# Two-input cells of a convolution grid: one transfer for two planes, and copies one row pair further

### What does this kernel compute?

```python
for col in range(NUM_COLS):
    for row in range(NUM_ROWS):
        if col == 0:
            ins = [input_tensor] if row == 0 else [outs[row - 1][-1]]
        elif row == 0:
            ins = [outs[row][0], outs[row + 1][1]]
        elif row == NUM_ROWS - 1:
            ins = [outs[row][0], outs[row - 1][-1]]
        else:
            ins = [outs[row][0], outs[row + 1][1], outs[row - 1][-1]]
        outs[row] = _cell(W[col, row], b[col, row], ins)
return outs[-1][0]
```

### What does the change do?

For all six two-input cells there is one scheme. The two streams lie in lanes 0 to 63, high in plane 0 and low in plane 1, and come from `cell_out` by one transfer per piece, as for three inputs. DVE copies both planes one pair further into lanes 64 to 127, a copy and a signal for each plane. Then every product takes 128 lanes without a pair offset: three shifts of plane 0 with high weights, three with low weights, three of plane 1 with high weights, 9 in all, also for (1,0). PE waits for the first copy before the first product and for the second before plane 1. Two-input weight sets have half the loaded width and one low part instead of two. The copies overwrite a padding row that the one-input scheme of the second grid needs at zero, so DVE clears it after the last cell of the first grid.

```diff
-NOT_PACKED = [(1, 0), (3, 1), (3, 2)]
+NOT_PACKED = [(3, 1), (3, 2)]
...
     if how == TWO_PACKED:
-        return taps(4 * Q, 0, 0) + [(4 * Q, 1, 0, dx, TAPS + dx) for dx in range(3)]
+        return [(4 * Q, plane, 0, dx, first + dx) for plane, first in ((0, 0), (0, 3), (1, 0)) for dx in range(3)]
...
-    TWO_PACKED: (4 * Q, TAPS, [(slice(2 * Q * off, 2 * Q * off + 2 * Q), slice(off, TAPS, 2), slice(TAPS, TAPS + 3))
-                               for off in range(2)]),
+    TWO_PACKED: (4 * Q, 3, [(slice(0, 4 * Q), slice(0, 3), slice(3, 6))]),
...
-                together = len(streams_in(tc, tr)) == 3
+                together = len(streams_in(tc, tr)) > 1
...
-        pack_no = {st: n + 1 for n, st in enumerate(late)}
+        pack_no = {}
+        for n, st in enumerate(late):
+            pack_no[st] = (pack_no[late[n - 1]] if n else 0) + (2 if len(streams_in(*SETS[st[1]][1:])) == 2 else 1)
...
+                    if k == 0 and n == 0 and scheme_of(SETS[i]) == TWO_PACKED:
+                        pe.wait_ge(packed, pack_no[st] - 1)
                     if k == 0 and st in pack_no and plane == 1 and steps[n - 1][1] != 1:
                         pe.wait_ge(packed, pack_no[st])
...
-                        for off in range(2):
-                            last = dve.tensor_copy(to[2 * Q * off:2 * Q * off + 2 * Q, :, 1, 0:PAIRS],
-                                                   to[0:2 * Q, :, 0, off:off + PAIRS])
-                        last.then_inc(packed, 1)
+                        for plane in range(2):
+                            dve.tensor_copy(to[2 * Q:4 * Q, :, plane, 0:PAIRS],
+                                            to[0:2 * Q, :, plane, 1:STORED]).then_inc(packed, 1)
...
+                if last_cell and i < N_GRID:
+                    for r in (0, ROWS - 1):
+                        dve.memset(inp[b][r][2 * Q:3 * Q, :, 0, 0, :], 0.0)
```

More of the change, by code:

```diff
@@ L104, in target @@
     return {RIGHT: (c + 1, r), UP: (c + 1, r - 1), DOWN: (c, r + 1)}[stream]
-ONE, TWO, TWO_PACKED, THREE, THREE_PACKED = range(5)
+ONE, TWO_PACKED, THREE, THREE_PACKED = range(4)
 def scheme(c, r):
     plain = (c, r) in NOT_PACKED
-    return {1: ONE, 2: TWO if plain else TWO_PACKED, 3: THREE if plain else THREE_PACKED}[len(streams_in(c, r))]
+    return {1: ONE, 2: TWO_PACKED, 3: THREE if plain else THREE_PACKED}[len(streams_in(c, r))]
 def places(c, r, stream):
@@ L127, in places @@
         return [(0, 0, 0), (1, 1, 0), (0, 2, 0)]
-    if len(ins) == 2:
-        return [(0, i, 0), (1, 2 + i, 0)]
     return [(0, i, 0), (1, i, 1)]
@@ L140, in products @@
         return taps(3 * Q, 0, 0)
-    if how == TWO:
-        return taps(4 * Q, 0, 0) + taps(2 * Q, 0, TAPS)
     if how == TWO_PACKED:
-        return taps(4 * Q, 0, 0) + [(4 * Q, 1, 0, dx, TAPS + dx) for dx in range(3)]
+        return [(4 * Q, plane, 0, dx, first + dx) for plane, first in ((0, 0), (0, 3), (1, 0)) for dx in range(3)]
     if how == THREE:
@@ L153 @@
     ONE: (3 * Q, TAPS, [(slice(2 * Q, 3 * Q), slice(0, TAPS), slice(0, TAPS))]),
-    TWO: (4 * Q, TAPS, [(slice(0, 2 * Q), slice(0, TAPS), slice(TAPS, 2 * TAPS))]),
-    TWO_PACKED: (4 * Q, TAPS, [(slice(2 * Q * off, 2 * Q * off + 2 * Q), slice(off, TAPS, 2), slice(TAPS, TAPS + 3))
-                               for off in range(2)]),
+    TWO_PACKED: (4 * Q, 3, [(slice(0, 4 * Q), slice(0, 3), slice(3, 6))]),
     THREE: (3 * Q, TAPS, [(slice(0, 3 * Q), slice(0, TAPS), slice(TAPS, 2 * TAPS))]),
@@ L1001, in weight_set @@
         return np.concatenate([a, b, c], axis=1)
-    return np.concatenate([v] * {ONE: 3, TWO: 2, TWO_PACKED: 2, THREE: 1}[how])
+    if how == TWO_PACKED:
+        taps = v.reshape(2 * Q, 3, 2, m)
+        return np.concatenate([taps[:, :, 0], taps[:, :, 1]]).reshape(4 * Q, 3 * m)
+    return np.concatenate([v] * {ONE: 3, THREE: 1}[how])
 def kernel(x, L0_conv_W, L0_conv_b, L1_conv_K, L3_conv_W, L3_conv_b):
```

### Where does the old version spend its time?

One profiled execution on the slowest core, in us unless ns is written; L12 is line 12 of the kernel. 1 busy time (PEld: TensorE's weight loads), 2 busy tenths in 40 slices (PEclk: granted clock), 3 DMA queues, 4 the chain that ended last, 5 costly groups with the idle time before them and its releaser, 6 DMA issues.

```text
span 518.2 us, 10848 instructions
## 1 busy us (share of the span) xinstructions
PE 409.8 (79%) x4114; PEld 198.4 (38%) x4114; DVE 343.2 (66%) x757; ACT 261.5 (50%) x399; POOL 244.5 (47%) x475
## 2 busy tenths in 40 slices
PE   4568599998979897886555564699998989897874
PEld 3222234454534453433223322235454434453341
DVE  4997656734576248878887997657634576248876
ACT  2868855343424337554620858764442524237563
POOL 9063748774489333600000064648854479333600
PEclk9757569999999899978675878579998999899989
DMA  3023676565786533400000033687655786534401
GB/s 99 0 65 63 153 181 171 124 139 110 174 181 136 111 66 89 97 19 18 1 1 0 0 86 75 135 184 172 129 130 122 170 175 135 110 69 88 90 10 42
DMA packets 34819, 50.76 MB, mean 98 GB/s; under 512 B 13680, under 2 KB 22608, under 8 KB 34768
## 3 DMA queue, kind: packets, MB, share of 16 engines
q1 hardware_dynamic: 20176, 29.27, 24.9%
q0 software_dynamic: 14592, 20.80, 18.7%
HBM read 10.00 MB, written 0.52 MB: 20 GB/s over the span
## 4 chain that ended last, share of the span: by engine, by line
DVE 33%; PE 25%; SPq 13%; ACT 11%; DMA 8%; issue 7%; POOL 1%; DVEq 0%; ACTq 0%
PE bank L580 24%; SPq L511 13%; DMA inp<-cell_out 6%; DVE cell_out L939 6%; DVE inp L691 5%; DVE inp L698 4%; ACT act_out L751 3%; DVE inp L907 3%; ACT inp L698 2%; DVE cell_out L933 2%; ACT inp L691 2%; DVE w L783 2%; DVE inp L673 2%; DVE inp L679 2%; DVE inp L904 1%
## 5 line engine op out<-in xcount | busy, mean ns | idle before, releaser
L580 PE MATMUL bank<-inp,w 128*64 128x512 f16 (+3 forms) x3648 | 361.3, 417 | 83.6 <-DVE inp L679 18.6
L562 POOL DMA_DIRECT2D inp<-cell_out x384 | 203.6, 538 | 201.9 <-DVE cell_out L939 197.1
L580 PEld LDWEIGHTS bank<-inp,w 128*64 128x64 f16 (+3 forms) x3648 | 161.9, 109 | 270.8 <-issue 117.3
L939 DVE TENSOR_TENSOR cell_out<-act_out,cell_out 128x512 f16<-128x512 f32 x132 | 91.0, 695 | 57.1 <-ACT act_out L751 53.9
L751 ACT ACTIVATE act_out<-bank,bias 128x512 f32<-128x512 f32 x136 | 91.5, 682 | 58.8 <-PE bank L580 53.1
L746 ACT ACTIVATE cell_out<-bank,bias 128x512 f16<-128x512 f32 x56 | 38.6, 690 | 112.3 <-PE bank L580 106.3
L691 ACT COPY inp<-cell_out 32x544 f16<-32x544 f16 (+1 forms) x60 | 40.4, 673 | 33.2 <-DVE cell_out L939 32.7
L933 DVE CAST cell_out<-act_out 128x512 f16<-128x512 f32 x76 | 32.7, 430 | 29.6 <-ACT act_out L751 28.1
L552 POOL DMA_DIRECT2D shifts<-inp x48 | 29.0, 610 | 45.9 <-DMA inp<-cell_out 44.4
L698 ACT COPY inp<-cell_out 16x578 f16<-16x578 f16 (+1 forms) x60 | 42.2, 703 | 1.5
L698 DVE COPY inp<-cell_out 16x578 f16<-16x578 f16 (+1 forms) x120 | 39.6, 330 | 2.1
(11 more groups left out here) (43 smaller groups left out, 104.9 us busy)
## 6 DMA issues: line engine op xcount, KB each, us to landing
inp<-cell_out POOLq DMA_DIRECT2D x192, 34.0 KB, 2.8
inp<-cell_out SPq DMA_DIRECT2D x184, 34.0 KB, 2.5
inp<-cell_out SPq DMA_DIRECT2D x80, 72.2 KB, 3.1
inp<-cell_out SPq DMA_DIRECT2D x80, 71.2 KB, 3.2
raw<-weights_in SPq DMA_DIRECT2D x8, 672.0 KB, 6.3
inp<-cell_out POOLq DMA_DIRECT2D x96, 36.1 KB, 2.4
inp<-cell_out POOLq DMA_DIRECT2D x96, 35.1 KB, 2.4
shifts<-inp POOLq DMA_DIRECT2D x16, 144.5 KB, 2.8
```

Source lines behind the costliest of these rows:

```text
L562: pool.dma_start(to, source).then_inc(signal, 16)
L580: last = pe.matmul(bank[j % BANKS][p:p + m, :], w16[0:rows, i % W_RING, w:w + m], source[:, off:off + PAIRS, dx:dx + SIDE], start=n == 0, ...
L939: dve.tensor_tensor(low, t, high, ALU.subtract).then_inc(cell_written, 1)
```

### How long did it take before?

| | us |
|---|---|
| median of three runs | 525.16 (523.86 to 525.73) |
| the profiled execution | 520.04 |
| its span, first to last instruction | 518.2 |
| PE busy | 409.8 (79%) |
| DVE busy | 343.2 (66%) |
| ACT busy | 261.5 (50%) |
| POOL busy (nearly all DMA issues) | 244.5 (47%) |

### What did the forecast say?

SP's issue queue was taken as the bound, with a backlog from half 0. 36.2 us won less 3.9 lost, 32.3 net, took 520.04 to 487.7 by profile, 493 as median; range 486 to 500, eight in ten 486 to 510.

### What happened to the run time?

The edit saved 5.5% of the run time.

The changed kernel takes 496.18 us (median of four runs, 495.22 to 498.61) where the kernel before took 525.44 in the same comparison: a ratio of 0.945 (0.941 to 0.950), 29 us less. Beside the later experiments it stood at 497.1 and 0.946 (0.942 to 0.950). The profiled execution was 496.45 us, its span 494.6. (The runs of one variant, POOL's streams plane by plane, spread from 492 to 504 us, and three of the four count as slow, so it has no ratio and gives no verdict.)

The account below looks back on a forecast made before the run.

Parts of the forecast that it names:

- Fewer issues: Merged transfers take eight SP issues from ahead of the piece PE awaits in (0,2): 5.2 us less 0.7 lag, 9.0 in all.
- Fewer products: Cell (1,0) does 9 products per image instead of 12, 24 matmuls fewer per grid on PE's path: 6.0 us won.
- Five waits per grid and three slow starts: PE's idle time from (1,1) to (2,2) all goes, 16.2 us, and three slow-clock starts with it, 5.0 us.
- rival A: Merged transfers lag or DVE's queue in (2,0) and (1,3) becomes late; half the idle time stays: 506 us, chance 0.24.
- The new wait of PE: First product needs the copy; second halves of (2,3) and (3,3) start later, 1.8 us per grid, 3.6 lost in all.
- The copies: Cell (1,0)'s four new copy pairs in DVE's queue at (0,2) cost nothing; 5.8 us if their cover goes.
- the memsets: Four small memsets on DVE, two between the first grid's last addition and its statistics: 0.3 us lost, between 0.3 and 1.4.
- From trace to median: Whole kernel: 487.7 us by the profile's measure; the median before stood 1% above its profile, so 493 was predicted.
- B: Only the products count; awaited pieces are bound by something beside SP's turn, so waits stay: 523 us, chance 0.07.
- C: At DOWN landings at cell starts, merged transfers are served no faster than two single ones: slower, 530.5 us, chance 0.08.
- the sign that I had set for C: Times to landing of merged transfers in bursts passing 4 us would show the prediction wrong in favour of C.

### Why was the prediction right, and where it was not?

**Fewer issues** (9.0 predicted, 8.0 in the traces). Right in place, and in size but for 0.9 in the second grid: 4.4 and 3.6 of 4.5 each. But what the term lacked was not all lag. The piece that PE waits for in the first grid, before and after:

```profile
L507 SPq DMA_DIRECT2D inp<-cell_out x2: 589/593/597, 57.3 to 58.0; - x2
...
DMA to landing us min/median/max: 2.3/2.3/2.3
```

It is issued 4.3 us earlier and lands 2.3 us after its issue where it took 2.5: no lag. In the second grid it is issued 4.2 us earlier and lands after 3.1 us where it took 2.4: a lag of 0.7. The rest of the 5.2 was lost on SP, whose issues I had taken at a fixed 0.645 us: in this batch one took 2.15. By the rule of the Trainium skill (SBUF — State Buffer, "Door 1: The DMA port swizzle") the lag would have been 0.2 at most; the first grid agrees, the second does not, and the four pieces above land up to 7.6 us after their issue when the engines are full.

**Fewer products** (6.0 predicted, 6.8 between the traces). Right: PE runs on without a gap, and 120 products take 13.74 us in the first grid, 0.115 each and so a little faster than the 0.125 that I had put. That it reaches the end of the kernel needs the waits behind it to go: the experiment with the products alone kept about half.

**Five waits per grid and three slow starts** (21.2 predicted, 11.9 in the traces). This is the step that failed, at its sentence "I take all of the idle time as gone, 16.2 us; what is late next is PE itself". In the second grid of this trace it holds: 10.7 won of 8.1 + 2 x 1.7 = 11.5. In the first, 1.2 of 9.8: two starts still wait, and (1,2) in its first half, which had no wait before, is one of them. What was late next was not PE but DVE in front of its early copies, which I had priced at nothing wherever they stood already. I had looked at the copies that the change adds and not at the old ones that would be reached earlier than their data. The prediction had DVE's queue becoming late when PE comes earlier, under rival A, but in other cells ((2,0) and (1,3)) and with packs, casts and weight corrections as the cause. So the first grid went A's way, the second mostly the forecast's.

**The new wait of PE** (3.6 predicted, 2.1 measured). Right in the cells, but not in the halves. The waits of 3.1 us stand at the first halves of (2,3) and (3,3), where PE had waited 2.2 and 2.3 us before; the second halves, at which I had put the loss, wait 0.4 and 0.2 us for the copy, much as before. Which half the 2.1 us come from was not separated. **The copies** of (1,0) cost nothing that can be seen, as forecast. **Between the grids** 1.0 was lost, where I had put 0.3 for the memsets, with bounds of 0.3 and 1.4. The memsets were sized rightly: each pair of them takes 0.19 or 0.20 us, and up to the statistics of the first grid 0.2 is lost. The other 0.8 comes behind them and has nothing to do with them that the trace shows; half of it is in the second half of the convolution, where PE takes 1.96 us for the 24 products that took 1.51.

**From trace to median.** The sum was made against 520.04 and gave 487.7; the profiled execution after took 496.45, 8.8 us more. 493 lay nearer to the measured 496.2 than this, because I set the 1% by which the median of before stood over its profile on the result too, and after the change profile and median agree. Of the 32.3 us forecast the traces show 23.6 and the medians 29.3, so some of the closeness is luck.

**The rivals.** B and C fell: the restart in (0,2) moved, and the kernel is faster. But the sign that I had set for C, landings over 4 us in bursts, did occur (4.6 to 7.6). It was a bad sign: a landing costs only what somebody waits for it.

### What carries over to other kernels?

Where one queue issues many small transfers, look first at which piece the next stage waits for and how many stand ahead of it: sorting the queue by need gave more here (35 us) than the whole change with its merged issues (29), and after the sorting the merging was worth nothing that the runs can tell. When a change brings a stage forward, go through the waits that were free before on every in-order engine and ask whether their data come forward as much; a stalled copy on DVE held up writes, and through them a transfer that had nothing to do with it. And a saving on PE is not yet a saving of time while landings stand behind it: the 24 products per grid, 6 us of PE's work, were worth 3.4 us in the kernel before, and whether they come out whole once the queue is sorted these runs can't tell.

### What was not expected of the hardware?

An issue of SP isn't a constant 0.59 us. Of the four issues at 82.9 to 85.7 two took 1.56 and 1.72 us, and the trace shows no wait for a semaphore in them. Full DMA engines alone don't explain it: over these two the share is 1.00, but the issue of 1.68 us in the earlier trace rows, at 180.4, has a share of 0.45 over its length. By the Trainium skill (Perfetto Trace Analysis, "DMA Instruction — HWDGE (DVE, Sync)") the record of such an issue holds the wait for the descriptor generator and the generation itself, and not the movement of data; no run here tells the wait from the generation.

A fuller set of DMA engines moved less: 165 GB/s at a share of 1.04, against 215 at 0.79 in the trace of before. The share counts the time that packets took, so it shows crowding and not bytes.
